# Angles and decay rates of all tokens computed in the routing and expert stages of a complex state-space layer with top-1 experts

### What is the reference?

```
xn     = layernorm(x)
zxbcdt = xn @ in_proj_w.T                       # z 512, xBC 640, dt 8 heads
dt     = softplus(zxbcdt[..., -8:] + dt_bias)
xBC    = silu(causal_conv4(xBC));  x_ssm, B, C = split(xBC)
theta  = clip(theta_base + (tanh(xn @ theta_w1) @ theta_w2).reshape(.., 8, 32), -pi/2, pi/2)
lam    = lambda_base + viscosity_eta * theta**2
log_z  = complex(-lam * dt, theta * dt)         # summed over a chunk of 64 tokens
y      = real(C . state),  state = exp(cumsum(log_z)) * state + sum(A * B * x_ssm * dt)
g      = rmsnorm((y + x_ssm * D) * silu(z)) * norm_w
mixer  = g @ out_proj_w.T
probs  = softmax(xn @ router_w + router_b);  e = argmax(probs)
expert = max(probs) * (xn @ expert_w[e] + expert_b[e])
out    = x + mixer + expert
```

### What does the change do?

The angles and rates of all tokens are now computed before the mixer. In the routing, TensorE multiplies the hidden rows, loaded back from HBM in 8 pieces of 1024 tokens, with the small matrix (4 matmuls of 512 columns a piece), between the four parts of the sort; ScalarE clips one side and writes the result over the transposed input, once that part of it has been stored. For this the store of the transposed input goes ahead of the loads of the expert weights in the queue. In the expert stage, for each of 16 groups of 512 tokens, ScalarE clips the other side, squares and scales, VectorE multiplies both with dt, and SyncE loads dt (4 transfers to 512 KB) and stores angle and rate (4 transfers, 1 MB) to `rates_d`. In the mixer a macro's 512 KB of rates are loaded, and the scans work on them in place; the matmuls, the clip, both products and `front_lambda` are gone. All five hand-written orders are new: prologues are longer, and front parts run further ahead of back parts than before.

```diff
...
+        rates_d = scratch("rates_d", (MACROS, P, 2, GROUPS2, MT))
...
-
         early_xn = [early[:, b * KT * MT:(b + 1) * KT * MT].rearrange("p (k t) -> p k t", k=KT) for b in range(XN_BUFS)]
...
+        early_rates = [early[:, (10 + 4 * b) * MT:(14 + 4 * b) * MT].rearrange("p (k g t) -> p k g t", k=2, g=GROUPS2) for b in range(2)]
+        HIDDEN_COLS = 4 * MT
+        early_hidden = [early[0:LORA + 1, 12 * MT + b * HIDDEN_COLS:12 * MT + (b + 1) * HIDDEN_COLS] for b in range(2)]
...
+            PIECES = TOKENS // HIDDEN_COLS
+            IN_PIECE = HIDDEN_COLS // GT * GROUPS2
+            x_stored, X_STORED = a_loaded, 16 * QUADS
+            hidden_in, HIDDEN_IN = a_lora_stored, 16 * (GROUPS // 2)
+            theta_scaled, hidden_ones, theta_done, theta_kept = a_veps, a_rstd, a_turned, a_evac
+            theta_banks = [bank(n) for n in (0, 1, 4, 5)]
+
+            def theta_place(n, j):
+                at = n * HIDDEN_COLS + j // GROUPS2 * GT
+                return turned[:, j % GROUPS2, at:at + GT]
...
+                    sp.dma_start(wl2s[:, :], w_lora2s).then_inc(rest_in, 16)
+                    for n in range(4):
+                        part = slice(n * (TOKENS // 4), (n + 1) * (TOKENS // 4))
+                        sp.dma_start(xnT_d[:, :, part], turned[:, :, part]).then_inc(x_stored[n], 16)
                     sp.dma_start(w8, w_exp).then_inc(r_ew, 16)
...
-                    for n in range(4):
-                        part = slice(n * (TOKENS // 4), (n + 1) * (TOKENS // 4))
-                        sp.dma_start(xnT_d[:, :, part], turned[:, :, part]).then_inc(x_stored, 16)
...
+                    def load_hidden(n):
+                        act.wait_ge(hidden_ones, GROUPS + 2)
+                        if n >= 2:
+                            act.wait_ge(theta_done, GROUPS + IN_PIECE * (n - 1))
+                        act.dma_start(early_hidden[n % 2][0:LORA, :], hiddenT_d[:, n * HIDDEN_COLS:(n + 1) * HIDDEN_COLS]).then_inc(hidden_in[n % 2], 16)
+
+                    def keep_theta(n):
+                        act.wait_ge(x_stored[n * 4 // PIECES], X_STORED + 16)
+                        for j in range(IN_PIECE):
+                            act.wait_ge(theta_done, GROUPS + IN_PIECE * n + j + 1)
+                            nc.scalar.activation(theta_place(n, j), theta_banks[j], ACT.Relu, scale=-1.0, bias=k("clip")).then_inc(theta_kept, 1)
+
+                    load_hidden(0)
+                    load_hidden(1)
+                    act.wait_ge(rest_in, 32)
+                    nc.scalar.activation(wl2s[:, :], wl2s[:, :], ACT.Copy, scale=1.0 / TWO_PI).then_inc(theta_scaled, 1)
+                    keep_theta(0)
+                    load_hidden(2)
+                    keep_theta(1)
+                    load_hidden(3)
                     act.wait_ge(ids_in, 16)
                     for n in range(PARTS):
                         part = slice(n * PT, (n + 1) * PT)
                         for t in range(n * PT + ON_VECTOR, (n + 1) * PT):
                             last = nc.scalar.activation(id_hot[:, t, 0, :], tile_hot[:, t, :], ACT.Copy, scale=float(t))
                         last.then_inc(id_ready, 1)
-
+                        for p in ((2, 3), (4, 5), (6,), (7,))[n]:
+                            keep_theta(p)
+                            if p + 2 < PIECES:
+                                load_hidden(p + 2)
+
...
                     flat = onehot.rearrange("p t e -> p (t e)")
                     nc.tensor.matmul(bank(3), k("before"), flat, start=True, stop=True).then_inc(rp, 1)
                     nc.tensor.matmul(bank(2), k("ones"), flat, start=True, stop=True).then_inc(rp, 1)
+
+                    def theta(n):
+                        pe.wait_ge(hidden_in[n % 2], HIDDEN_IN + 16 * (n // 2 + 1))
+                        for j in range(IN_PIECE):
+                            if n:
+                                pe.wait_ge(theta_kept, GROUPS + IN_PIECE * (n - 1) + j + 1)
+                            at = j // GROUPS2 * GT
+                            nc.tensor.matmul(theta_banks[j], wl2s[:, j % GROUPS2 * P:(j % GROUPS2 + 1) * P], early_hidden[n % 2][:, at:at + GT],
+                                             start=True, stop=True).then_inc(theta_done, 1)
+
+                    pe.wait_ge(theta_scaled, GROUPS + 1)
...
                             last = nc.tensor.matmul(bank(6)[:, 0:2 * SLOT_TILES], row_hot[:, t, :], id_hot[:, t, :, :], start=(t == 0), stop=(t == TILES - 1))
-                    last.then_inc(order_ready, 1)
+                        if n == PARTS - 1:
+                            last.then_inc(order_ready, 1)
+                        for p in ((2, 3), (4, 5), (6,), (7,))[n]:
+                            theta(p)
...
             e_turned, e_evac, e_mm, e_added = ([sem(f"{n}{b}") for b in range(2)] for n in ("e_turned", "e_evac", "e_mm", "e_added"))
-            DT_STEPS, BOUND_READ, ROUTE_READ = 11, 18, 23
+            DT_STEPS, BOUND_READ, ROUTE_READ = 11, 18, 21
+            r_tokens.again()
+            r_tokens.take(2 * HEADS * NBLK)
+            rate_dt = [r_tokens.take(GROUPS2, GT) for _ in range(2)]
+            rate_lam = [r_tokens.take(GROUPS2, GT) for _ in range(2)]
+            rate_dt_in, rate_stored, RATE_PUT = a_put[0:2], a_put[2:4], 16 * QUADS
+            theta_clipped, theta_squared, lam_ready, rates_ready = a_small, a_small_evac, a_lora, a_norm
+
...
                     sp.wait_ge(da, 4)
                     for n in range(4):
                         sp.dma_start(dtT_d[:, n * 16 * P:(n + 1) * 16 * P].rearrange("h (t s) -> t h s", s=P),
                                      dtT[:, n, :]).then_inc(dt_stored, 16)
                     sp.wait_ge(dt_stored, 64)
+                    by_row = dtT_d.rearrange("(g x e) t -> x e g t", x=2, e=2)
+
+                    def load_dt(dst, first, count, landed):
+                        for e in range(2):
+                            for half in range(2):
+                                sp.dma_start(dst[e * HEADDIM + half:(e + 1) * HEADDIM:2, :, :],
+                                             by_row[half, e, :, first:first + count][None, :, :].broadcast_to([NBLK, GROUPS2, count])).then_inc(landed, 16)
+
+                    def store_rates(g):
+                        sp.wait_ge(rates_ready, GROUPS + 2 * (g + 1))
+                        for kind, src in enumerate((rate_theta(g), rate_lam[g % 2])):
+                            for half in range(2):
+                                sp.dma_start(rates_d[2 * g + half, :, kind, :, :], src[:, :, half * MT:(half + 1) * MT]).then_inc(rate_stored[g % 2], 16)
+
+                    for g in range(GROUPS):
+                        if g >= 2:
+                            sp.wait_ge(rates_ready, GROUPS + 2 * (g - 1))
+                        load_dt(rate_dt[g % 2], g * GT, GT, rate_dt_in[g % 2])
+                        if g:
+                            store_rates(g - 1)
                     sp.wait_ge(dv, ROUTE_READ)
...
+                        load_dt(early_dt[m], m * MT, MT, dt_stored)
+                    sp.wait_ge(rate_stored[0], RATE_PUT + 64)
+                    for m in range(2):
+                        sp.dma_start(early_rates[m], rates_d[m, :, :, :, :]).then_inc(dt_stored, 16)
+                    store_rates(GROUPS - 1)
...
                     evacuate(0, 1)
                     act.wait_ge(dp, 1)
                     nc.scalar.activation(dtT.rearrange("p n s -> p (n s)"), bank(0), ACT.Copy).then_inc(da, 1)
+                    def rates(g):
+                        b = g % 2
+                        nc.scalar.activation(rate_theta(g), rate_theta(g), ACT.Relu, scale=-1.0, bias=k("span")).then_inc(theta_clipped, 1)
+                        act.wait_ge(theta_clipped, GROUPS + g + 1)
+                        after(act, rate_stored[b], RATE_PUT + 64 * (g // 2))
+                        nc.scalar.activation(rate_lam[b], rate_theta(g), ACT.Square, scale=-TWO_PI, bias=k("halfpi")).then_inc(theta_squared, 1)
+                        act.wait_ge(theta_squared, GROUPS + g + 1)
+                        for n in range(GROUPS2):
+                            last = nc.scalar.activation(rate_lam[b][:, n, :], rate_lam[b][:, n, :], ACT.Identity, bias=c("lbs", n), scale=c("etas", n))
...
+
...
                         for b in range(2):
                             evacuate(i + 1, b)
                             store(i, b)
+                            rates(2 * i + b)
...
+
+                    def rates(g):
+                        b = g % 2
+                        dve.wait_ge(rate_dt_in[b], RATE_PUT + 64 * (g // 2 + 1))
+                        dve.wait_ge(theta_squared, GROUPS + g + 1)
+                        nc.vector.scalar_tensor_tensor(rate_theta(g), rate_theta(g), CLIP, rate_dt[b], ALU.subtract, ALU.mult).then_inc(rates_ready, 1)
+                        dve.wait_ge(lam_ready, GROUPS + g + 1)
```

(215 more changed lines are left out.)

453 lines of the change are left out of this document (235 added, 218 removed).

### What did one profiled run look like?

The page is one execution under the profiler, slowest core; times in us unless marked ns, Lnnn a source line. Parts: engine busy times, 40 slices in busy tenths (PEclk is TensorE's granted clock), DMA queues, the critical chain, the costliest instruction groups (busy, mean ns, idle before and its releaser), DMA issues.

```text
span 1078.1 us, 25306 instructions
## 1 busy us (share of the span) xinstructions
PE 978.1 (91%) x8702; PEld 804.9 (75%) x8702; DVE 923.4 (86%) x1487; ACT 853.5 (79%) x1771; POOL 355.0 (33%) x347
## 2 busy tenths in 40 slices
PE   4872699876899999999999999999999999999995
PEld 2532477664688888888888888888888888888874
DVE  5849732249999999999999999999999999999961
ACT  3964222138889999999999999999999999999972
POOL 1210677300213343333323332323334243333332
PEclk9995699886899999999999999999999999999998
DMA  7969587614354756556665656666656566665652
GB/s 248 321 221 395 159 248 213 150 49 130 126 165 146 197 158 178 170 164 184 170 205 150 195 149 194 159 187 174 188 164 173 170 175 180 170 195 150 184 176 57
DMA packets 150083, 193.74 MB, mean 180 GB/s; under 512 B 20958, under 2 KB 110223, under 8 KB 148544
## 3 DMA queue, kind: packets, MB, share of 16 engines
q1 hardware_dynamic: 114752, 146.70, 40.5%
q0 software_dynamic: 24672, 34.36, 16.8%
q10 hardware_dynamic: 10528, 11.01, 3.1%
HBM read 75.99 MB, written 40.63 MB: 108 GB/s over the span
## 4 chain that ended last, share of the span: by engine, by line
PE 64%; issue 5%; ACT 4%; POOL 2%; DVE 2%; DMA 0%; SPq 0%; POOLq 0%; ACTq 0%; DVEq 0%
PE ps L900 20%; PE ps L1036 9%; PE ps L980 6%; PE ps L1016 5%; PE ps L1027 5%; PE ps L1044 4%; PE ps L992 3%; PE ps L1005 3%; PE ps L968 3%; PE ps L956 3%; PE ps L926 2%; DVE conv L1380 1%; POOL plus_tile L1590 1%; POOL rms L1612 1%; SPq L812 0%
## 5 line engine op out<-in xcount | busy, mean ns | idle before, releaser
L900 PE MATMUL ps<-early,win 128*128 128x256 f32 x1152 | 275.4, 390 | 11.0 <-DVE theta L1387 6.8
L900 PEld LDWEIGHTS ps<-early,win 128*128 128x128 f32 x1152 | 214.2, 193 | 45.7 <-DVE theta L1387 7.2
L1590 POOL DMA_INDIRECT plus_tile<-expert_d,slot_of x64 | 102.8, 1606 | 216.4 <-DMA out<-plus_tile 146.2
L1380 DVE SCALAR_TENSOR_TENSOR conv<-x_pre,col,conv 128x512 f32<-128x512 f32 x240 | 163.0, 749 | 7.1 <-ACT conv L1131 7.0
L1036 PE MATMUL ps<-wout,g 128*128 128x256 f32 x512 | 122.9, 383 | 3.1 <-ACT o_tile L1253 2.8
L1612 POOL TENSOR_TENSOR rms<-ms,cst 128x1 f32<-128x1 f32 x64 | 52.6, 823 | 213.0 <-ACT ms L1244 212.9
L1036 PEld LDWEIGHTS ps<-wout,g 128*128 128x128 f32 x512 | 93.5, 190 | 19.4 <-issue 8.4
L1596 POOL DMA_DIRECT2D plus_tile<-x x64 | 60.9, 956 | 99.7 <-ACT plus_tile L1237 99.7
L551 POOL DMA_INDIRECT r_tiles<-xn_d,token_of x72 | 68.7, 954 | 71.6 <-POOLq L408 48.5
L1605 POOL DMA_DIRECT2D plus_tile<-o_tile x62 | 69.5, 1126 | 42.9 <-ACT o_tile L1253 34.7
L682 DVE TENSOR_TENSOR r_tiles<-ps,r_expw 128x256 f32<-128x256 f32 x72 | 25.5, 418 | 67.6 <-PE ps L569 64.7
(11 more groups left out here) (172 smaller groups left out, 2244.0 us busy)
## 6 DMA issues: line engine op xcount, KB each, us to landing
cin_s<-cin SPq DMA_DIRECT2D x128, 129.0 KB, 2.6
rep<-bc_d SPq DMA_DIRECT2D x128, 128.0 KB, 2.9
grow_s<-grow SPq DMA_DIRECT2D x128, 128.0 KB
bup_s<-bup SPq DMA_DIRECT2D x128, 128.0 KB, 2.1
cown_s<-cown SPq DMA_DIRECT2D x128, 128.0 KB, 2.4
expert_d<-r_tiles ACTq DMA_DIRECT2D x18, 512.0 KB, 3.3
xn_d<-r_tokens SPq DMA_DIRECT2D x16, 512.0 KB, 4.4
xnT_d<-r_turned SPq DMA_DIRECT2D x4, 2048.0 KB, 24.0
```

Source lines behind the costliest of these rows:

```text
L900: last = nc.tensor.matmul(dst, win[:, kt, n * P:(n + 1) * P], xn_in[b][:, kt, :], start=(kt == 0), stop=(kt == KT - 1))
L1380: nc.vector.scalar_tensor_tensor(conv[:, ct, :], x_pre[:, ct, tap:tap + PT], c("conv_w", ct * D_CONV + tap), conv[:, ct, :], ALU.mult, ALU ...
L1590: pool.indirect_dma_start(plus_tile[m % 2][ch][:, :], None, expert_d, bass.IndirectOffsetOnAxis(ap=slot_of[:, t:t + 1], axis=0)).then_inc( ...
```

### How fast was the old version?

| what | value |
|---|---|
| measured, median of 3 (lowest to highest) | 1076.12 us (1075.08 to 1079.89) |
| profiled execution | 1079.94 us, span 1078.1 us |
| PE, matmul | 978.1 us, 91% of the span |
| DVE | 923.4 us, 86% |
| ACT | 853.5 us, 79% |
| POOL | 355.0 us, 33% |
| DMA | 193.74 MB, mean 180 GB/s |

### What was predicted before the run?

The prediction took TensorE to bound the mixer. From 1076 us it took 40 off in the mixer and added 25 in the routing and 28 in the expert stage, about 1089 us, range 1045 to 1122.

### What happened to the run time?

The edit cost 6.2% of the run time.

The changed kernel takes 1143.99 us (median of 8 runs, 1141.62 to 1148.35) against 1077.60 us for the kernel before (8 runs, 1075.08 to 1079.89). The ratio is 1.0622, with a 95% interval of 1.0601 to 1.0644: slower by 66 us. So the stages account for 56 of these 66 us, and the rest is this choice of executions.

The account below looks back on a forecast made before the run.

Parts of the forecast that it names:

- The forecast of slower: Whole kernel: slower, at 1089 us, with a chance of 0.60, against 0.30 for faster and 0.10 for the same.
- fewer gaps: Mixer: less work on VectorE and ScalarE may close some TensorE gaps, so 40 us saved instead of about 36.
- the step that failed: Routing: 32 angle products at 1.13 us each at full clock, partly hidden, make the routing 25 us longer.
- its sum: Whole kernel: 1076 - 40 (mixer) + 25 (routing) + 28 (expert stage), about 1089 us.
- fit under VectorE's chain: Routing: the first 8 products are hidden beside VectorE's work; the rest follow one another with the sort.
- ScalarE's added work fits: Expert stage: ScalarE's added 3.6 us per group fits a group of about 6 us.
- The way to the other side that was named: Three stages: transfers fill idle time, routing grows 10 us, mixer gains 50, about 1045 us; chance of faster 0.30.

### Why was the prediction wrong: what the work cost in the two stages ahead of the mixer?

**The outcome.** The kernel became 66 us slower (1143.99 against 1077.60 us) because the work moved out of the mixer costs more where it was put. By the profiled executions the mixer gained 35.7 us, the routing lost 51.0 us and the expert stage 40.7 us. With 24 of the 32 angle products left out of the routing, and 15 of 16 stores and 14 of 16 loads left out of the expert stage, the same kernel took 1055.83 us, 88.2 us less; with the first edit alone it took 46.5 us less and with the second alone 40.4. That shows the two costs: the angle products at half clock between the parts of the sort, and the 25 MB of transfers in the expert stage.

**Direction.** The forecast of slower was right; the size was not. It put 1089 us, 13 us slower, and the measured time lies above its range of 1045 to 1122 us.

**The mixer: right, but for the gaps.** The prediction said that TensorE bounds the mixer and that taking the angle matmuls out would save about 36 us, 1.13 us a macro, and 40 with fewer gaps. The stage became 35.7 us shorter, 1.15 us a macro. No gaps were closed: TensorE was busy 99.3% of the middle of the mixer before and 97.3% after.

**The routing: this is the step that failed.** The prediction priced the products at 1.13 us each at full clock, said that they cost twice that at the 0.5 that the routing showed, and then took full clock, for which it gave no reason, and put 25 us. The stage lost 51.0 us, and these 26 us more are the largest part of the 43 us by which the three stages together miss its sum (13 us in the expert stage and 4 in the mixer are the rest). The granted clock stayed at 0.50, the level of 1.2 GHz, through stretches of 14.02 us in which TensorE was never idle; 8 products took those 14.02 us, 1.75 us each. The 24 that lie between and behind the parts of the sort came to 42.4 us (14.02 + 14.02 + 7.19 + 7.19). All of them lay on the way to the first gather. With them left out it started at 125.5 us instead of 162.0, and the kernel took 1097.44 us. In another run the hidden rows stood twice in the tile, each with half the weights, so that the same products ran over 113 partitions instead of 49, with the same 512 columns. The granted clock was 0.71 to 1.00 in the windows that hold mostly products, the 24 took 27.1 us, which is the 1.13 us each that the prediction had for full clock, the first gather started at 145.6 us, and the kernel took 1122.48 us. So about 16 us of the stage's loss hang on the clock that the narrow products were granted. The other 10 us that were missing stand in no term of the prediction's sum: with the products at its own price the stage still lost 34.6 us. It said that ScalarE must turn each result over before the next part of the sort and put nothing for it; with the 24 products left out, ScalarE's copies (4.7 us for 8) and its own share of the sort set a pace of 7.6 us a part where it had been 3.9. And the first 8 products did not quite fit under VectorE's chain: the sort began 3.2 us later.

The Trainium skill, TensorE: Matmul & The Clock Gate, Part 1, says that "the default state is throttled, and activity releases the throttle." By that rule the clock should have risen in these stretches; the trace does not agree, since 14.02 us of unbroken matmuls over 49 rows left it at 0.50, and it even fell from 1.00 to 0.50 while the first of them ran without a gap. It agrees for the run with 113 rows, where the clock came back to 1.00 during the products.

**The expert stage: the load was right, the time was not.** The prediction counted 143 us of all 16 DMA engines; the trace has a share of 0.94 of 154 us, 145 us. It then set these 143 us against a stage of 115 us, 28 us more, as if the queues could be full from its first moment. They were not: dt has to be computed and stored before the first load of it, which was issued 19 us after the first gather, and in the first 18 us of the stage the share was 0.37. From then on the share was 0.93 to 1.06 to the end, and the stage took 154 us instead of 113, 40.7 us more. With nearly all of the added transfers left out the stage took 119.4 us and the kernel 1103.56 us; with nearly all of the added computation left out instead, the stage took 158.7 us and the kernel 1140.29 us (one run). The prediction also said that ScalarE's added work fits, and it did. Of the two kinds of transfer the stores are two thirds of the bytes and the ones that did not fit: with them alone left out the stage took 123.7 us (one run). The share was still 0.94 to 1.00 from 180 us on, so the loads of dt left little room. The loads alone were not left out in any run.

The Trainium skill, Trainium Kernel Development and Optimization, Key Constraints, says that transfers issued from SyncE, ScalarE and GpSimd run on the same 16 DMA engines. The trace agrees: the gathers that GpSimd issues landed after a median of 6.1 us, with 3.4 us before the change, though in this stage only SyncE's queue had been given more to do.

**The way to the other side that was named** (a routing only 10 us longer, transfers near 424 GB/s, a mixer 50 us faster) failed in all three parts: 51 us, 304 GB/s over the stage, 36 us.

**What stays open.** The medians of the timed runs lie 66 us apart and the profiled executions 56; the profiled one of the changed kernel was 7.3 us below its median. One thing that varies is the routing: in two profiled executions with the same routing code the first 8 products took 13.99 us instead of 11.76, all of them at half clock, and the first gather started at 165.3 and 165.6 us instead of 162.0. Where the rest arises was not looked for. The expert stage took 157.2 and 158.8 us where only the products had been changed, so its 154.1 us are good to some 5 us. Why 49 rows left the clock low, beyond the fact that 113 rows did not, was not settled either: the wider products also carried a second copy of the data.

### What carries over to other kernels?

Before work is moved out of a bound stage, price it in the place where it goes, by the clock and the queue share that this place shows: here 36 us came out of a mixer at full clock and 92 us went into two stages with a half clock and nearly full transfer queues. What is computed ahead has to be stored and read back, and the bytes must fit into the free share of the queues (the part of the time in which the DMA engines are not busy) from the moment when they can start, not from the start of the stage. And work that is put between the links of a dependent chain lengthens the chain even if its engine had been idle.

### What did the runs show of the hardware that I had not expected?

TensorE busy 5.00 of 5 us, window after window, did not raise its granted clock from 0.50 while its fp32 products contracted over 49 partitions; eight of 512 columns took 14.02 us. The first of these products began at 1.00 and the clock fell to 0.50 while they ran without a gap. Over 113 partitions the same eight took 7.68 us, at a granted clock of 0.92 in that window.
